# Toeplitz loads cut by output column and sixteen channels, and no filler matmuls, in a metaformer block

**Profile.** The page is one execution under the profiler, slowest core; times in us unless marked ns, Lnnn a source line. Parts: engine busy times, 40 slices in busy tenths (PEclk is TensorE's granted clock), DMA queues, the critical chain, the costliest instruction groups (busy, mean ns, idle before and its releaser), DMA issues.

```text
span 279.8 us, 8114 instructions; the slowest of 8 cores (276.8 to 279.8 us)
## 1 busy us (share of the span) xinstructions
PE 215.9 (77%) x1979; PEld 149.8 (54%) x1979; DVE 214.2 (77%) x890; ACT 204.3 (73%) x544; POOL 173.1 (62%) x372
## 2 busy tenths in 40 slices
PE   0002846667998888999978999999999997778771
PEld 0001312235998788945876676666766663344440
DVE  2679879983337764742688999999999999989765
ACT  2197976893275667583698999989999988865663
POOL 8952111419999935310122678877798788778783
PEclk9999975999999999999999999999999999999998
DMA  6985531362466566159100011001111111000112
GB/s 141 278 254 123 109 102 25 110 216 76 136 217 213 188 174 227 56 152 374 77 2 4 1 40 42 37 2 41 39 41 40 41 40 40 37 6 37 39 41 75
DMA packets 14410, 27.22 MB, mean 97 GB/s; under 512 B 4773, under 2 KB 7515, under 8 KB 14364
## 3 DMA queue, kind: packets, MB, share of 16 engines
q1 hardware_dynamic: 14364, 26.70, 30.9%
HBM read 21.77 MB, written 4.93 MB: 95 GB/s over the span
## 4 chain that ended last, share of the span: by engine, by line
PE 42%; DVE 18%; issue 12%; SPq 11%; DMA 11%; ACT 3%; DVEq 1%; POOL 0%; ACTq 0%; POOLq 0%
PE PS L1317 8%; DMA hs<-xb 8%; SPq L475 7%; DVE work L1228 6%; PE PS L1391 6%; PE PS L1393 5%; PE PS L1392 5%; PE PS L1400 4%; PE PS L1345 3%; DMA toep<-tap_table 3%; PE PS L1327 2%; PE PS L1354 2%; DVE stats L1024 2%; DVE stats L1157 1%; DVE XN L1174 1%
## 5 line engine op out<-in xcount | busy, mean ns | idle before, releaser
L897 ACT ACTIVATE work<-PS,wsel 128x128 f32<-128x128 f32 x256 | 79.3, 382 | 14.3 <-PE PS L1393 13.5
L1228 DVE SCALAR_TENSOR_TENSOR work<-PS,wsel,work 128x128 f32<-128x128 f32 x192 | 65.1, 341 | 9.6 <-PE PS L1393 3.4
L1391 PE MATMUL PS<-weh,XN 128*128 128x384 f16 (+1 forms) x128 | 44.9, 351 | 10.7 <-DVE work L1228 5.4
L1317 PE MATMUL PS<-toep,XN 128*128 128x112 f16 x768 | 48.0, 224 | 6.2 <-DMA toep<-tap_table 4.4
L1317 PEld LDWEIGHTS PS<-toep,XN 128*128 128x128 f16 x768 | 46.9, 98 | 7.5 <-issue 7.5
L1393 PE MATMUL PS<-weh,XN 128*128 128x384 f16 (+1 forms) x128 | 45.0, 352 | 0.0
L1392 PE MATMUL PS<-wel,XN 128*128 128x384 f16 (+1 forms) x128 | 45.0, 351 | 0.0
L684 POOL TENSOR_TENSOR work<-work 128x512 f32<-128x512 f32 x31 | 39.5, 1274 | 3.4 <-ACT work L897 3.3
L915 ACT ACTIVATE work<-XN,nmr,rstd 128x127 f32<-128x127 f32 x64 | 28.7, 526 | 0.0
L1391 PEld LDWEIGHTS PS<-weh,XN 128*128 128x128 f16 x128 | 12.4, 97 | 28.8 <-issue 23.9
L1285 PE MATMUL PS<-XN,perm 128*128 128x512 f16 x36 | 17.2, 477 | 12.6 <-DVE XN L1068 6.0
(11 more groups left out here) (156 smaller groups left out, 563.5 us busy)
## 6 DMA issues: line engine op xcount, KB each, us to landing
toep<-tap_table SPq DMA_DIRECT2D x64, 169.8 KB
hs<-xb SPq DMA_DIRECT2D x9, 512.0 KB, 7.7
XN<-xt SPq DMA_DIRECT2D x8, 512.0 KB, 9.3
y<-work SPq DMA_DIRECT2D x15, 256.0 KB, 2.0
raw<-expert_w SPq DMA_DIRECT2D x1, 512.0 KB
tap_table<-toep SPq DMA_DIRECT2D x2, 238.0 KB, 4.3
wlast<-expert_w SPq DMA_DIRECT2D x1, 448.0 KB
hs<-xb SPq DMA_DIRECT2D x1, 320.0 KB, 3.4
```

The lines of the kernel that those rows point to most:

```text
L897: ins = a.activation(ys[:, r, e * C:(e + 1) * C], PY[2 * (r % 2) + 1][:, e * C:(e + 1) * C], ACT.Copy, scale=wsel[:, n % TD, r, DV + e:DV ...
L1228: v.scalar_tensor_tensor(out=acc[:, n % OD, r], in0=PY[2 * (r % 2)][:, e * C:(e + 1) * C], scalar=wsel[:, n % TD, r, e:e + 1], in1=acc[:, ...
L1317: ins = p.matmul(into[:, :, :, lo:hi], XN[:, c, xl, s * WB:s * WB + NBLK], taps[:, :, :, u:u + hi - lo, wl], start=t == 0, stop=t == len(t ...
L1391: p.matmul(bank, hi, wh[s], start=True, stop=False)
```

**Timings so far.**

| | us |
|---|---|
| median of 3 runs (280.52 to 282.84) | 280.82 |
| the profiled execution, its own time | 281.67 |
| its span, slowest core (others from 276.8) | 279.8 |
| PE busy | 215.9 (77%) |
| VectorE busy | 214.2 (77%) |
| ScalarE busy | 204.3 (73%) |
| GpSimd busy | 173.1 (62%) |

**Reference program.**

```python
# x: (4, 128, 128, 128) = image, row, column, channel
u = layer_norm(x)                            # over channels
gate_A, gate_B = sigmoid(conv7x7(u, gA)), sigmoid(conv7x7(u, gB))   # depthwise, circular
b_t = conv7x7(u, B) * gate_B                 # a_t: the kernel A itself, padded with zeros, * gate_A
h = exp(scan over 8 equal steps of a_t, b_t in log space)
x = x + h @ W_out + b_out
t = layer_norm(x)
x = x + sum over the 2 largest of 8 experts: share * (t @ expert_w[e] + expert_b[e])
```

**Patch.** Each Toeplitz load now covers one of the 8 output columns for 16 channels and writes 56 neighbouring partitions; before, it covered 4 output columns for 8 channels, one half of the rows, and 40 partitions. For this the partitions are ordered by column first (in the input's layout, which the host makes, and in the permutations), the table in DRAM holds only the 7 columns of taps, without zeros around them, and there are two buffers of 16 channels in place of four of 8. The number of loads stays 64. The fillers, 42 ahead of the pipeline and 4 at each of four places in it, go.

```diff
-    JT, IT = HALO_W + BW - 1, NU + SH - 1
+    IT = NU + SH - 1
-    J0, I0 = JT - HALO_W, BH - 1
+    J0, I0 = BW - 1, BH - 1
-    TB = 4
-    WG = 2
-    GW = BW // WG
-    RUN = GW * CH * ROW - (SH - 1)
+    TC = 16
+    TCHUNKS = C // TC
+    TB = 2
+    LINE = TC * ROW
+    RUN = LINE - (SH - 1)
...
-        toep = sb("toep", [KP, TB, BW, CH, ROW], f16)
+        toep = sb("toep", [KP, TB, BW, TC, ROW], f16)
...
-        tbl = nc.dram_tensor("tap_table", [CHUNKS, NS, JT, CH, ROW], f16).ap()
+        tbl = nc.dram_tensor("tap_table", [TCHUNKS, KS, NS, TC, ROW], f16).ap()
...
-        FILLERS, GAP_FILLERS, COLD_GROUPS = 42, 4, 3
...
-            def table_store(c):
+            def table_store(n):
 
                 for s in range(NS):
-                    src = table[c::CH, s, J0:J0 + KS].rearrange("p j n i -> p j (n i)")
-                    sp.dma_start(tbl[:, s, J0:J0 + KS, c], src).then_inc(table_out, 16)
-
-            def zero_rows(j0, j1):
-
-                n = (j1 - j0) * CH * ROW
-                src = toep[0:CHUNKS * NS, TB - 1].rearrange("p w c x -> p (w c x)")[:, 0:n]
-                sp.dma_start(tbl[:, :, j0:j1].rearrange("n s j c x -> (n s) (j c x)"), src).then_inc(zeros_out, 16)
-
-            def toep_load(n, g):
-
-                wait_from_one(sp, conv_done, n - TB + 1)
-
-                w0, w1 = J0 - (g + 1) * GW + 1, J0 - g * GW + KS
-                for s in range(NS):
-                    src = bass.AP(tensor=tbl.tensor, offset=((n * NS + s) * JT + w0 + g * GW) * CH * ROW,
-                                  ap=[[CH * ROW, w1 - w0], [1, SH], [1, RUN]])
-                    row = s * PW16 * SH
-                    dst = toep[row + w0 * SH:row + w1 * SH, n % TB, g * GW:(g + 1) * GW]
-                    sp.dma_start(dst.rearrange("p w c x -> p (w c x)")[:, 0:RUN], src).then_inc(toep_in[n % TB], 16)
-
-            sp.wait_ge(toep_zero, TB)
-            zero_rows(0, J0)
-            zero_rows(J0 + KS, JT)
+                    src = table[n * TC:(n + 1) * TC, s].rearrange("p j n i -> p j (n i)")
+                    sp.dma_start(tbl[n, :, s].rearrange("j c x -> c j x"), src).then_inc(table_out, 16)
+
+            def toep_load(n, w):
+
+                wait_from_one(sp, conv_done, (n - TB + 1) * TC // CH)
+                src = bass.AP(tensor=tbl.tensor, offset=n * KS * NS * LINE, ap=[[LINE, KS * NS], [1, SH], [1, RUN]])
+                dst = toep[(J0 - w) * BH:(J0 - w + KS) * BH, n % TB, w]
+                sp.dma_start(dst.rearrange("p c x -> p (c x)")[:, 0:RUN], src).then_inc(toep_in[n % TB], 16)
+
...
-            for n in range(CHUNKS * WG):
-                toep_load(*divmod(n, WG))
+            for n in range(TCHUNKS * BW):
+                toep_load(*divmod(n, BW))
...
-            for k, m0, size, k0 in ((0, 0, 32, 32), (1, 32, 24, 0), (2, 32, 24, 24)):
-                for s in range(NS):
-                    part_of = perm[:, k, s * 64 + m0:s * 64 + m0 + size]
-                    ins = g.affine_select(out=part_of, in_=part_of, compare_op=ALU.not_equal, fill=1.0,
-                                          base=-(s * 64 + k0), pattern=[[-1, size]], channel_multiplier=1)
+            for k, m0, size, k0 in ((0, 0, BW, BW), (1, BW, EDGE_W, 0), (2, BW, EDGE_W, EDGE_W)):
+                part_of = perm[:, k, m0 * BH:(m0 + size) * BH]
+                ins = g.affine_select(out=part_of, in_=part_of, compare_op=ALU.not_equal, fill=1.0,
+                                      base=-k0 * BH, pattern=[[-1, size * BH]], channel_multiplier=1)
...
-                m, buf = c // CH, (c // CH) % TB
+                m, buf = c // CH, (c // TC) % TB
+                if c % TC == 0:
+                    p.wait_ge(toep_in[buf], 16 * BW * (c // (TC * TB) + 1))
                 if c % CH == 0:
-                    p.wait_ge(toep_in[buf], 16 * WG * NS * (m // TB + 1))
                     wait_from_one(p, val, m - PSLOTS + 1)
...
             p.wait_ge(prep, PREP_ALL)
             p.wait_ge(val, CHUNKS - PSLOTS + 1)
-            def filler(bank, count):
-                for k in range(count):
-                    p.matmul(bank, ident[:, :], ident[:, :].unsqueeze(1).broadcast_to([128, 4, 128]),
-                             start=True, stop=True)
-
-            filler(PS[:, 0], FILLERS)
...
                 for piece, n in due(pieces, u):
                     piece(n)
-                    if (piece == turn_h and n == 0) or (piece == project and n < COLD_GROUPS):
-                        filler(PY[3], GAP_FILLERS)
```

More of the change, by code:

```diff
@@ L130, in metaformer_half_image @@
         wk = work[:, :]
-        table = wk[:, 0:NS * JT * ROW // 2].bitcast(f16).rearrange("p (s j n i) -> p s j n i", s=NS, j=JT, n=CELL)
-        at = NS * JT * ROW // 2
+        table = wk[:, 0:NS * KS * ROW // 2].bitcast(f16).rearrange("p (s j n i) -> p s j n i", s=NS, j=KS, n=CELL)
+        at = NS * KS * ROW // 2
         cx = wk[0:CORNER_HALF, at:at + 2 * C].rearrange("p (t c) -> p t c", t=2)
@@ L262, in metaformer_half_image @@
         table_out = sem("table_out")
-        zeros_out = sem("zeros_out")
         x_in = [sem(f"x_in{i}") for i in range(XB)]
@@ L499, in _ @@
             sp.wait_ge(table_ready, 2 * NS)
[L500 to L503, removed]
+            for n in range(TCHUNKS):
+                table_store(n)
+            sp.wait_ge(table_out, 16 * NS * TCHUNKS)
             sp.wait_ge(toep_zero, TB)
-            for n in range(CHUNKS * WG):
-                toep_load(*divmod(n, WG))
+            for n in range(TCHUNKS * BW):
+                toep_load(*divmod(n, BW))
             sp.wait_ge(conv_done, CHUNKS)
@@ L987, in tap_cells @@
                 first = I0 - s * SH
-                return taps, table[:, s, J0:J0 + KS, 2 * k:2 * k + 2, first:first + KS]
+                return taps, table[:, s, :, 2 * k:2 * k + 2, first:first + KS]
             def table_of_taps():
@@ L1313, in _ @@
                 into = bank[:, (c % 4) * 2 * NPX:(c % 4 + 1) * 2 * NPX].rearrange("p (k w r) -> p k w r", k=2, w=BW)
-                taps = toep[:, buf, :, c % CH].rearrange("p w (k l u) -> p k w u l", k=2, l=2)
+                taps = toep[:, buf, :, c % TC].rearrange("p w (k l u) -> p k w u l", k=2, l=2)
                 terms = [(rows, *part) for rows in (upper, lower) for part in parts]
@@ L1457 @@
         main = padded[:, 0:W].reshape(RB, BH // SH, SH, PAIRS, PW16, C)
-        main = main.transpose(1, 4, 2, 0, 3, 5).reshape(KP, RB * PAIRS, C)
+        main = main.transpose(4, 1, 2, 0, 3, 5).reshape(KP, RB * PAIRS, C)
         edge = np.zeros((2 * EDGE * BH, EDGE_W, C), x.dtype)
         edge[0:RB * BH] = padded[:, W:W + EDGE_W]
-        edge = edge.reshape(2, EDGE, BH // SH, SH, EDGE_W, C).transpose(2, 0, 4, 3, 1, 5)
-        edges = np.zeros((BH // SH, PW16, SH, EDGE, C), x.dtype)
-        edges[:, 0:2 * EDGE_W] = edge.reshape(BH // SH, 2 * EDGE_W, SH, EDGE, C)
+        edge = edge.reshape(2, EDGE, BH // SH, SH, EDGE_W, C).transpose(0, 4, 2, 3, 1, 5)
+        edges = np.zeros((PW16, BH // SH, SH, EDGE, C), x.dtype)
+        edges[0:2 * EDGE_W] = edge.reshape(2 * EDGE_W, BH // SH, SH, EDGE, C)
         xb = np.concatenate([edges.reshape(KP, EDGE, C), main], axis=1)
```

**Outcome.** Slower: a run takes 3.8% more time than it did.

| | before | changed |
|---|---|---|
| median of 4 runs, us | 281.83 (280.52 to 284.32) | 292.82 (291.34 to 294.31) |
| profiled execution, us | 281.67 | 294.07 |
| its span, slowest core, us | 279.8 | 292.5 |

The changed kernel is slower: the ratio is 1.038, 95% interval 1.027 to 1.049. The forecast of 282.5 us had the side right, but the time lies above its range of 274 to 291.

The account below looks back on a forecast made before the run. The prediction took the convolution and the lead-in to the second half to set the order of work; +3.5 (loads) - 5.5 (fillers gone) + 4 (half clock) - 0.5 (zero stores) = +1.5, so 282.5 us, range 274 to 291.

Parts of the forecast that it names:

- the forecast's central step: Convolution: all eight loads of a group must land before its first matmul, with one group, 6.0 us, to work on meanwhile.
- an issue of 1.0 us: Convolution loads: issue time could grow with 56 rows in place of 40, to 1.0 us, for 291 us in all.
- The step that failed: Convolution: a group's loads need 7 x 0.8 + 3.0 = 8.6 us, so the stage ends about 3.5 us later.
- The 3.0 us: Convolution loads: landing estimated to shrink from about 4.2 to about 3.0 us, with half the bytes per engine and shorter queue.
- the gap after the stage: After the convolution: TensorE idles 4.7 us, then is sparsely used; half clock expected for some 10 us.
- the earlier first transposes: After the convolution: fillers hold the first transposes of h back by 4.3 us, which dropping them saves.
- the short groups: Lead-in to the second half: four filler groups, 0.9 us each, partly hidden in waits; dropping them gives perhaps 1.2 us.
- 1 us in each of four steps: Chain from transpose to projection: half clock costs about 1 us more in each of its first four steps, 4 in all.
- The zero stores: Stores of zeros, gone in the changed kernel: a gain of 0.5 us.
- The opposite case: Convolution: issue falls to about 0.5 us, a group loads in 6.5, TensorE bounds, clock recovers early: 275 us; faster 0.34.

**Why the forecast had the side right and the size wrong.**

**The main cause** of the 11 us is the coarser hand-over of the Toeplitz buffers: two buffers of sixteen channels, filled by eight loads that must all have landed, in place of four buffers of eight channels and four loads. The convolution grew from 52.6 to 66.0 us on the slowest core of each, from 51.4 to 63.3 on the mean of eight cores, and the rest of the span gave back 0.6 to 0.9. With the old load shape and the fillers kept and only the hand-over made as coarse, the kernel took 299.2 us against 281.8; the new shape gives 5.9 us of that back, as the new loads with the fillers put back took 293.4 us. That is as long as without fillers (292.8), so the fillers have no part in the loss. The new shape with a hand-over as fine as before was not run. That the loop would bind (a group of sixteen channels is done and releases a buffer, eight loads fill it, the group two further on is computed) was the forecast's central step, and it held. So the side was no luck, but the upper end of the range, 291 us, had been put there for an issue of 1.0 us, which did not occur.

**The step that failed** is the size of that loop: "a group needs 8.6 us ... the stage ends about 3.5 us later"; the stage took 13.3 us longer on the slowest core, 11.9 on the mean. Two terms were off, told here for the slowest core. A group took 10.4, 9.3 and 9.2 us to arrive: eight issues came every 0.87 us (0.78 and a gap of 0.09), not every 0.80, and the last needed 4.2 us and then 3.2 to 3.3 to let the matmuls go on, where 3.0 was put in throughout. From the first issue to the last it took 6.1 to 6.2 us in place of 5.6. And the matmuls on the loop were taken at 6.0 us a group, while the first group after a wait took 8.15, 7.43 and, at the end, 7.40 us. Two groups a loop were to cost 6.0 + 8.6 = 14.6 us; they cost 16.4, 17.5 and 16.7. Added up (1.8 + 2.9 + 2.1), with 1.5 more before the last group and 1.4 in it, that is 9.7 of the missing 9.8 us; about half of it is loads that came late, half matmuls at the lower clock.

The 3.0 us came near, but from a wrong reading. The forecast took a load of the kernel before to land in 4.2 us, from the last issue, at 109.1, to the matmuls that went on at 113.39, and shortened that. Those matmuls had waited for an earlier load, as the chain of waits shows (start us, us, what):

```profile
105.86 7.28 DMA toep<-tap_table
113.39 6.01 PE PS L1317 x96
```

So in a long unbroken row of old loads a landing took 7.3 us. Handed over in eights, the old loads landed in 6.1, 4.6 and 5.2 us, the new ones in 3.94, 2.97 and 3.03. The true saving is larger than the 1.2 us reckoned, from a larger starting value; that the estimate of 3.0 still fitted was partly luck.

**The clock inside the convolution** was the term left out. The forecast priced the clock only for the gap after the stage; but most of the new waits of 2 to 5 us did the same in the stage. In the window of the first long wait the granted clock averaged 0.68, and with matmuls of no use run in the waits it stayed at 1.00, every group after a wait took 5.9 us, and the kernel 290.0 us in place of 292.8: the clock is worth some 3 us of the 11. (On the slowest core the slow groups add 4.9 us; with the waits filled the stage shrank by 2.9 on the mean of eight cores, as the row of issues then binds.) The Trainium skill, "TensorE: Matmul & The Clock Gate", Part 1, has two states of the array's clock, 1.2 and 2.4 GHz, set by how busy the array has been; the traces agree, the same group of fp32 transposes taking 0.71 to 0.83 us at a granted clock of 1.00 and 1.13 at 0.50, and an average such as 0.68 can be read as a mixture of the two. A wait in a loop can then be paid twice: as the wait, and in the slower group behind it, whose end releases the next load.

**Issue or transfer.** Both set the 9.2 us. With half the loads issued by ScalarE's queue, waits fell from 13.8 to 7.5 us and the kernel to 287.2; the landing after the last issue then grew to 4.3 us, so what is saved at issue is in part paid in the transfers. That the new shape spreads a load wider is real: with equal hand-over a group arrives 1.7 to 1.9 us earlier than with the old one. A load now moves 118.7 KB in place of 169.8. The Trainium skill, "DMA: Bandwidth & Descriptors", section "Why a DMA increments its semaphore by 16 and not by 1", has a DMA use the largest number of engines up to 16 that divides both sides' slowest dimension, so 10 for the old load (10 rows to 40 partitions) and 14 for the new (14 to 56). The traces agree for the old load: in the kernel before, the DMA share in stretches full of loads was 0.61 to 0.65, and ten of sixteen is 0.63, so those ten were probably busy all the time. With the new load the share between two groups was 0.47 to 0.52, well under fourteen of sixteen (0.88), so no stretch shows the fourteen; there the engines had room, and the row of issues set the pace.

**The fillers.** Forecast: 4.3 us from the earlier first transposes, 1.2 from the short groups, 4 lost to the clock (1 us in each of four steps), so a gain of 1.5. Measured in the changed kernel: the first transposes came 4.2 us earlier, and a step at the half clock took 4.2 us in place of 2.9. What that cost up to the first expert matmul depended on when the full clock came back. On five cores it was there from the third transposes on, as on core 1 here (the changed kernel's timeline, columns as above):

```profile
132.97 1.13 PE L1311 MATMUL PS<-identf,hs 128*128 128x128 f32 x4 [4.70 <-DVE hs L1116]
136.47 1.12 PE L1311 MATMUL PS<-identf,hs 128*128 128x128 f32 x4 [2.37 <-ACT hT L858]
140.65 0.82 PE L1311 MATMUL PS<-identf,hs 128*128 128x128 f32 x4 [0.93 <-ACT hT L858]
```

There 2.7 us were lost, a net gain of 1.5. On the other three, the slowest core among them, it came with the fifth, 5.4 us were lost, and the net was a loss of 1.2. So the mechanism was as told, and its price right on five cores, partly by luck (four steps of 1 us were forecast, two of 1.3 and more came), and 2.7 us too low on the core that sets the time. Removed alone, the fillers changed nothing that could be measured: 282.25 us, ratio 0.999 (0.995 to 1.003). What decides between two and four slow steps stays open.

**The zero stores** were to give 0.5 us. Over the eight cores of each profiled execution the four kernels without them began the convolution at 65.2 to 65.8 us on average, the three with them at 66.3 to 66.4, so 0.7 us earlier. This fits the forecast, but the kernels without zero stores also have the new table and partition order, and no run separates them.

**The opposite case**, an issue of 0.5 us because a load has fewer bytes, did not occur: 0.70 of the bytes, on 56 rows, took 0.78 us to issue, a little more than 0.74. The forecast had no row on how an issue scales, and allowed for it in its range; the time passed the range's end by 1.8 us without it. The clock inside the stage, for which the range had no room, is enough for that (with the waits filled the time was 290.0 us), and so are the late loads (with two issuing engines it was 287.2).

**What to carry to other kernels.**

When buffers are merged into fewer, larger ones of the same total, write out the loop: release, all issues of a group, landing, compute of the groups in between; a load that lands sooner can still lose to a hand-over that leaves one group to hide it in. Price the compute on that loop at the clock that its own waits will leave it, and read the interval between issues, gap included, off the trace. Matmuls that only keep the clock up were worth about what they delayed here: measure them alone before keeping or removing them. Compare a stage over all cores before pricing it: the slowest core was 2.7 us off the mean of eight in the convolution of the changed kernel.

**What the runs showed of the hardware that was not expected.**

- The time to issue such a load followed neither the bytes nor the rows: 0.74 us for 40 rows of 4.3 KB, 0.78 for 56 rows of 2.2 KB, and 0.79 on ScalarE's queue, with minimum and median within 0.005 us of each other.
- With half of the issues moved to a second queue, the last load landed 4.26 and 4.55 us after its issue, against 3.94, 2.97 and 3.03 with one queue.
- Behind waits of 2 to 5 us in a stream of matmuls that was otherwise dense, the granted clock fell to half in some cases (averages of 0.68 to 0.85 over 7 us), not in all: on the slowest core the group after the 3.42 us wait took 5.92 us, those after 4.72, 3.65 and 2.04 took 8.15, 7.43 and 7.40.
- The eight cores run the same program and differed in one execution by 2.7 us in the stretch from the first transposes of h to the first expert matmul, as the full clock came back two steps earlier on five of them than on three.
